# Second attention of a small vision tower: head products on alternating 64-row halves of the array, scores of two images in one matmul, spreading from 96 rows

### Which function is being tuned?

```python
latent = jnp.einsum('btc,rc->btr', hidden_states, basis_w)
core_sym = 0.5 * (core + core.T)
# head matrix M_h = core_sym + head_residual_h minus the mean residual of the heads
# scores[h] = (latent_q @ M_h) @ latent_k.T, scaled by 64 ** -0.5, causal over the 6 tokens
# softmax over the keys, times the values (16 channels a head), then o_w
```

### What was edited?

The latent's two copies now both serve. The head matrices are loaded twice, on rows 0 to 63 and 64 to 127, and formed on 128 partitions; head products take turns between the two row halves (pairs 0, 4, 1, 5, 2, 6, 3, 7, the second of each two on the lower rows with slot p = 1 of `latD`), and two that stand next to each other write to different banks. The copies' waits follow that order. A score matmul takes two images: 96 weight columns and 24 moving ones, so its 96 x 24 result holds each image's scores with its own keys (b = its number in the two) and with the other's. The mask, now 24 wide, sets the latter to -1e30. The softmax runs on 96 partitions with as many elements in each as before. Spreading has two weight sets, one for each image of the two: a matmul takes both head halves of the images b, 2 x 16 x (t+1) moving columns, and writes them where they stood before, which for one b is every other run of t+1 columns.

```diff
 CONS, CONS_N = offsets([("ident", P), ("headcol", KC * H8), ("mask", TP), ("mask_last", LASTW * NWIN),
-                        ("causal", T), ("slots", SW), ("spread", T * P), ("heads8", KC * P), ("mean", P)])
+                        ("causal", 4 * T), ("slots", SW), ("spread", 2 * T * P), ("heads8", KC * P), ("mean", P)])
...
-                for j in range(NP2):
-                    if j == 4:
+                for i in range(NP2):
+                    j, p = i // 2 + NP2 // 2 * (i % 2), i % 2
+                    rows = slice(p * R, (p + 1) * R)
+                    if j == NP2 - 2:
                         pe.wait_ge(s("vT_ready"), 2 * (g + 1))
                     mm(bank[4 * g + (0, 1, 3, 2)[j // 2]][:, (j % 2) * GT:(j % 2 + 1) * GT],
-                       heads[:, 2 * j:2 * j + 2, :], latT[:, g * GI:(g + 1) * GI, :], start=True, stop=True)\
+                       heads[rows, 2 * j:2 * j + 2, :], latD[rows, g * GI:(g + 1) * GI, p, :], start=True, stop=True)\
                         .then_inc(s("lt_done"), 1)
...
-                for i_ in range(GI):
+                for i_ in range(0, GI, 2):
                     im = g * GI + i_
-                    i = mm(bank[4 * g][0:NP2 * T, i_ * 2 * T:(i_ + 1) * 2 * T],
-                           ltT[:, im * T:(im + 1) * T, :], latD[:, im, :, :], start=True, stop=True)
+                    i = mm(bank[4 * g][0:AR, i_ * 2 * T:(i_ + 2) * 2 * T],
+                           ltT[:, im * T:(im + 2) * T, :], latD[:, im:im + 2, :, :], start=True, stop=True)
...
-                    for p in range(2):
-                        i = mm(bank[4 * g + 1 + t % 3][:, p * GT:p * GT + GI * (t + 1)], spread[:, t, :],
-                               att[0][:, g * GI:(g + 1) * GI, p, 0:t + 1], start=True, stop=True)
+                    for b in range(2):
+                        to = bank[4 * g + 1 + t % 3][:, 0:KC * GT].rearrange("p (k n) -> p k n", k=KC)
+                        to = to[:, :, 0:GI * (t + 1)].rearrange("p k (i b u) -> p k i b u", b=2, u=t + 1)[:, :, :, b, :]
+                        i = mm(to, spread[:, b, t, :],
+                               att[0][:, g * GI // 2:(g + 1) * GI // 2, b, :, 0:t + 1].rearrange("q i p u -> q p i u"),
+                               start=True, stop=True)
...
-                    dve.wait_ge(s("lt_done"), NP2 * g + 4 * n + 2)
+                    dve.wait_ge(s("lt_done"), NP2 * g + (3, 4)[n])
...
-                    act.wait_ge(s("lt_done"), NP2 * g + 4 * n + 4)
+                    act.wait_ge(s("lt_done"), NP2 * g + (7, 8)[n])
...
-        "heads": g["L1_attn_head_residual"].transpose(1, 0, 2), "core": g["L1_attn_core"],
+        "heads": twice(g["L1_attn_head_residual"].transpose(1, 0, 2)), "core": twice(g["L1_attn_core"]),
```

More of the change, by code:

```diff
@@ L45 @@
 NP2 = NH // 2
+AR = 2 * NP2 * T
 E8, FF, FC = 8, 1024, 8
@@ L164, in build @@
         xsum = carve(sums, 0, TILES, KX, WT)
-        tree = carve(sums, 0, NH // 2, R, parts=R)
+        tree = carve(sums, 0, NH // 2, R)
         small_row = sb("class_row_ln", [1, C])
@@ L202, in build @@
         ltT = carve(desk, o, TOK, NP2); o += NP2 * TOK
-        att = [carve(desk, o + i * 2 * TOK, IMAGES, 2, T, parts=NP2 * T) for i in range(2)]; o += 4 * TOK
+        att = [carve(desk, o + i * 2 * TOK, IMAGES // 2, 2, 2, T, parts=AR) for i in range(2)]; o += 4 * TOK
         vT = carve(desk, o, G, KC, GT); o += KC * TOK
@@ L206, in build @@
         prod = [carve(desk, o + i * KC * GT, KC * GT) for i in range(RING)]; o += RING * KC * GT
-        a_stat = carve(desk, o, 3, IMAGES * 2, parts=NP2 * T); o += 6 * IMAGES
+        a_stat = carve(desk, o, 3, IMAGES * 2, parts=AR); o += 6 * IMAGES
         assert o <= desk.shape[1], o
@@ L256, in build @@
             ("o_w", C), ("gate", E8))}
-        heads = w_of(layw, LAYW, "heads", NH, R, parts=R)
+        heads = w_of(layw, LAYW, "heads", NH, R)
         ident = w_of(cons, CONS, "ident")
@@ L260, in build @@
         mask_last = w_of(cons, CONS, "mask_last", parts=H8 * LASTW)
-        causal = w_of(cons, CONS, "causal", parts=NP2 * T)
+        causal = w_of(cons, CONS, "causal", parts=AR)
         slots = w_of(cons, CONS, "slots")
-        spread = w_of(cons, CONS, "spread", T, P, parts=NP2 * T)
+        spread = w_of(cons, CONS, "spread", 2, T, P, parts=AR)
         heads8 = w_of(cons, CONS, "heads8", KC, P, parts=H8)
@@ L1229, in _ @@
                                     bank[b][:, 0:2 * GT].rearrange("p (j n) -> p j n", j=2)).then_inc(s("lt_dve"), 1)
-            a3 = lambda i, g: att[i][:, g * GI:(g + 1) * GI].rearrange("p i a t -> p (i a) t")
+            a3 = lambda i, g: att[i][:, g * GI // 2:(g + 1) * GI // 2].rearrange("q i b p t -> q (i b p) t")
             st = lambda i, g: a_stat[:, i, g * GI * 2:(g + 1) * GI * 2]
-            bc = lambda v: v.unsqueeze(2).to_broadcast([NP2 * T, GI * 2, T])
+            bc = lambda v: v.unsqueeze(2).to_broadcast([AR, GI * 2, T])
+            a4 = lambda v: v.rearrange("q (i n) -> q i n", n=4 * T)
             def att_shift(g):
                 dve.wait_ge(s("att_scored"), g + 1)
-                tt(a3(0, g), bank[4 * g][0:NP2 * T, 0:2 * GT].rearrange("p (n t) -> p n t", t=T),
-                   causal.unsqueeze(1).to_broadcast([NP2 * T, GI * 2, T]), ALU.add).then_inc(s("att_chain"), 1)
+                flat_a = att[0][:, g * GI // 2:(g + 1) * GI // 2].rearrange("q i b p t -> q i (b p t)")
+                tt(flat_a, a4(bank[4 * g][0:AR, 0:2 * GT]),
+                   causal.unsqueeze(1).to_broadcast([AR, GI // 2, 4 * T]), ALU.add).then_inc(s("att_chain"), 1)
                 dve.wait_ge(s("att_chain"), 2 * g + 1)
@@ L1528, in _ @@
                 act.wait_ge(s("att_shifted"), g + 1)
[L1529 removed]
+                a1 = att[1][:, g * GI // 2:(g + 1) * GI // 2].rearrange("q i b p t -> q (i b p t)")
                 ac(a1, a1, ACT.Exp, scale=R ** -0.5).then_inc(s("att_exp"), 1)
@@ L1653, in _ @@
             pool.wait_ge(s("layw_in"), 16)
-            core = w_of(layw, LAYW, "core", parts=R)
-            coreT = w_of(layw, LAYW, "coreT", parts=R)
+            core = w_of(layw, LAYW, "core")
+            coreT = w_of(layw, LAYW, "coreT")
             nh = 1
@@ L1671, in _ @@
             hstep(pool.tensor_scalar(tree[:, 0, :], tree[:, 0, :], 1.0 / NH, None, ALU.mult))
-            hstep(pool.tensor_tensor(heads, heads, tree[:, 0:1, :].to_broadcast([R, NH, R]), ALU.subtract))
-            pool.tensor_tensor(heads, heads, core.unsqueeze(1).to_broadcast([R, NH, R]), ALU.add)\
+            hstep(pool.tensor_tensor(heads, heads, tree[:, 0:1, :].to_broadcast([P, NH, R]), ALU.subtract))
+            pool.tensor_tensor(heads, heads, core.unsqueeze(1).to_broadcast([P, NH, R]), ALU.add)\
                 .then_inc(s("heads_ready"), 1)
@@ L1716, in packed, with twice @@
     return out
+def twice(w):
+    return np.concatenate([w, w], 0)
 def constants():
@@ L1723, in constants @@
     mask_last = np.where(np.arange(LASTW * NWIN)[None] // NWIN == rows, 0.0, NEG)
-    jt = np.arange(NP2 * T)
-    causal = np.where(np.arange(T)[None] > (jt // NP2)[:, None], NEG, 0.0)
+    at = np.arange(AR)
+    im, jt = at // (NP2 * T), at % (NP2 * T)
+    late = np.arange(T)[None, None, None] > (jt // NP2)[:, None, None, None]
+    other = np.arange(2)[None, :, None, None] != im[:, None, None, None]
+    causal = np.where(late | other, NEG, np.zeros((1, 1, 2, 1)))
     chan = np.arange(P)
-    spread = (jt[:, None, None] == np.arange(T)[None, :, None] * NP2 + chan[None, None] // HD)
+    spread = (jt[:, None, None, None] == np.arange(T)[None, None, :, None] * NP2 + chan[None, None, None] // HD) \
+        & (im[:, None, None, None] == np.arange(2)[None, :, None, None])
     heads8 = np.arange(H8)[:, None, None] == (np.arange(KC)[:, None] * P + chan[None])[None] // DH
@@ L1767 @@
         "o_w": chunked(g["L1_attn_o_w"].T[perm]), "gate": chunked(g["L1_ffn_gate_w"].T),
-        "heads": g["L1_attn_head_residual"].transpose(1, 0, 2), "core": g["L1_attn_core"],
-        "coreT": g["L1_attn_core"].T, "bo_row": np.tile(g["L0_attn_b_o"], (P, 1)),
+        "heads": twice(g["L1_attn_head_residual"].transpose(1, 0, 2)), "core": twice(g["L1_attn_core"]),
+        "coreT": twice(g["L1_attn_core"].T), "bo_row": np.tile(g["L0_attn_b_o"], (P, 1)),
         "ob_row": np.tile(g["L1_attn_o_b"], (P, 1))})
```

### What does the profiler show before the change?

The page is one execution under the profiler, slowest core; times in us unless marked ns, Lnnn a source line. Parts: engine busy times, 40 slices in busy tenths (PEclk is TensorE's granted clock), DMA queues, the critical chain, the costliest instruction groups (busy, mean ns, idle before and its releaser), DMA issues.

```text
span 279.7 us, 4102 instructions
## 1 busy us (share of the span) xinstructions
PE 252.7 (90%) x1467; PEld 194.5 (70%) x1467; DVE 154.4 (55%) x392; ACT 66.8 (24%) x166; POOL 67.9 (24%) x130
## 2 busy tenths in 40 slices
PE   6999999998999899789579899979989599999994
PEld 4888888975798677677457799856558454555562
DVE  1476767567685554459947444554358962621212
ACT  1134424235754422113010340000000003301200
POOL 0254434330222210199334100001017060000000
PEclk9999999999999887689989995555579979999999
DMA  6567754999400047980000000000000000676002
GB/s 196 160 223 225 223 177 117 415 404 428 187 1 2 0 111 243 425 348 2 0 1 0 2 0 2 0 0 0 0 0 4 1 0 0 231 294 227 2 0 56
DMA packets 8626, 32.94 MB, mean 118 GB/s; under 512 B 1056, under 2 KB 2848, under 8 KB 6432
## 3 DMA queue, kind: packets, MB, share of 16 engines
q1 hardware_dynamic: 8608, 32.70, 32.6%
HBM read 32.30 MB, written 0.39 MB: 117 GB/s over the span
## 4 chain that ended last, share of the span: by engine, by line
PE 70%; DVE 19%; issue 3%; ACT 2%; POOL 2%; DMA 1%; SPq 1%; DVEq 0%; POOLq 0%
PE bank L372 15%; PE bank L816 5%; PE bank L790 5%; PE bank L660 5%; DVE desk L1153 3%; PE bank L731 3%; PE bank L362 3%; PE bank L538 3%; PE bank L716 3%; PE bank L824 3%; PE bank L761 3%; PE bank L516 2%; PE bank L492 2%; PE bank L651 2%; PE bank L708 2%
## 5 line engine op out<-in xcount | busy, mean ns | idle before, releaser
L372 PE MATMUL bank<-desk,attic 118*126 118x256 f32 x190 | 43.9, 379 | 1.4 <-DMA desk<-conv_w 1.4
L362 PE MATMUL bank<-zeros 128*128 128x256 f32 x142 | 41.6, 442 | 1.1 <-POOL small L1562 1.1
L372 PEld LDWEIGHTS bank<-desk,attic 118*126 118x126 f32 x190 | 34.4, 188 | 6.2 <-DMA desk<-conv_w 1.8
L362 PEld LDWEIGHTS bank<-zeros 128*128 128x128 f32 x142 | 30.0, 221 | 7.0 <-issue 1.2
L1569 POOL TENSOR_SCALAR small<-small 96x2 f32<-96x2 f32 (+2 forms) x15 | 3.4, 226 | 87.5 <-DVE small L1142 77.7
L660 PE MATMUL bank<-layw,desk 128*96 128x256 f32 x48 | 16.7, 514 | 5.7 <-DVE desk L1194 3.6
L1493 ACT ACTIVATE desk<-bank 128x384 f32<-128x384 f32 x8 | 3.9, 491 | 62.3 <-PE bank L644 62.3
L660 PEld LDWEIGHTS bank<-layw,desk 128*96 128x96 f32 x48 | 10.1, 221 | 11.4 <-DVE desk L1194 4.2
L857 DVE BATCH_NORM_STATS2 small<-desk 126x6 f32<-126x256 f32 x19 | 8.1, 426 | 17.2 <-ACT desk L1390 17.1
L870 DVE TENSOR_REDUCE window_sums<-attic 118x70 f32<-118x630 f32 (+1 forms) x19 | 14.8, 784 | 4.3 <-DMA attic<-patches 3.8
L1390 ACT ACTIVATE desk<-bank 126x256 f32<-126x256 f32 x19 | 7.3, 384 | 40.3 <-PE bank L372 40.3
(11 more groups left out here) (189 smaller groups left out, 458.9 us busy)
## 6 DMA issues: line engine op xcount, KB each, us to landing
resident_experts<-experts SPq DMA_DIRECT2D x10, 1024.0 KB, 14.8
attic<-experts SPq DMA_DIRECT2D x6, 1024.0 KB, 10.3
attic<-patches SPq DMA_DIRECT2D x19, 315.0 KB, 2.9
layw<-layer_w SPq DMA_DIRECT2D x1, 2760.0 KB, 11.8
desk<-tokenizer_w SPq DMA_DIRECT2D x4, 576.0 KB, 4.5
attic<-bias SPq DMA_DIRECT2D x8, 256.0 KB, 4.5
cons<-constants SPq DMA_DIRECT2D x1, 692.0 KB, 5.5
desk<-conv_w SPq DMA_DIRECT2D x5, 128.0 KB, 3.1
```

The source lines that it names most:

```text
L362: mm(bank[b][:, 0:C], zeros[:, 0:P], zeros[:, :], start=True, stop=True)
L372: i = mm(conv_bank[j][0:TP, 0:C], xt[j][0:KP, k, :], convw[0:KP, k, :], start=(k == 0), stop=(k == KX - 1))
```

### How long did it take before?

| | |
|---|---|
| median of 3 runs | 280.37 us (278.83 to 283.74) |
| the profiled execution | 281.46 us |
| its span, first to last instruction | 279.7 us |
| PE / DVE / ACT / POOL busy | 252.7 / 154.4 / 66.8 / 67.9 us |
| granted TensorE clock, mean over the span | 0.896 |
| second attention (L708 to the last L660) | 159.5 to 204.7 us |

### What was predicted before the run?

TensorE, at 1.2 GHz, was taken to bound the second attention. Terms -2.0 - 1.0 - 2.7 - 1.9 = -7.6 us from 281.46 gave 273.9, put at 273.4 us; range 269.5 to 280.0.

### Did it help?

The kernel now needs 3.9% less time.

| | before | changed |
|---|---|---|
| median, first measurement | 281.37 us (278.83 to 283.74, 4 runs) | 269.52 us (269.44 to 270.0, 4 runs) |
| ratio | | 0.961 (95%: 0.954 to 0.969) |
| profiled execution, its span | 281.46 us, 279.7 us | 270.0 us, 268.1 us |
| mean granted TensorE clock of that execution | 0.896 | 0.936 |
| first head product to the end of group 1's output projection | 45.2 us | 33.5 us |

The account below looks back on a forecast made before the run.

Parts of the forecast that it names:

- Head products: Second attention's head products: pairs on different row halves overlap, so scores begin earlier, -2.0 us.
- Rival 1: Head products: row halves don't overlap, so 0 there and 276.5 us in all; chance 15%.
- Scores: Score matmuls: 32 of 96 weight columns replace 64 of 48; -1.0 us, between +0.9 and -2.1.
- the two times that I had bounded it by: Clock's fall during scores: at 168.1 us, gain 2.1, or 3.2 us after scores begin, gain 0.3.
- The third bound: Scores: clock falls before 165 us, so 64 records of about 150 ns lose 0.9 us.
- rival 3: Clock in the second attention falls early and stays low, +0.9 for scores, 277.7 us; chance 8%.
- Switch waits: Spreads: 96-row matmuls end ten weight-load waits of 0.27 us beside 128-row ones, -2.7 us.
- rival 2: Spreads: the weight-load waits stay, coming from something other than row count, 278.5 us; chance 10%.
- Gapped outputs: Spreads: outputs that skip every other run of t+1 floats cost nothing, 0 us.
- rival 4: Spreads: gapped outputs slow them, 283.0 us at half pace; 5% mild form, 7% slow one.
- Clock's return: Group 1's output projection: clock back at 2.4 GHz before it, halving its 3.73 us, -1.9 us.
- Hidden: Larger constants load, later layer weights and POOL's head sums on 128 partitions stay off the path, costing nothing.

Follow-up runs that it names:

- e1: Changed kernel with all sixteen head products on the upper 64 rows; 273.15 us, 0.992 of the kernel before.
- e6: Kernel before with only the head products alternating between the two row halves; 276.37 us, ratio 0.995.
- e2: Kernel before with its spreads contracting 96 rows, the added 48 being zeros; 273.83 us, ratio 0.998.
- e5: Changed kernel measured again without edit, beside the kernel before; 269.69 us, ratio 0.978.
- e12: Changed kernel measured again without edit, on another chip; 268.31 us, 0.975 of the kernel before.
- e8: Changed kernel, three warming matmuls behind scores removed, two put among scores, one ahead of each group 0 spread from the third; 267.17 us, 0.973 of before.
- e11: Kernel before with one warming matmul ahead of each of group 0's spreads from the third on; 289.93 us, ratio 1.053.
- e9: Changed kernel with one warming matmul ahead of each of group 0's spreads from the third on; 269.94 us, 0.986 of before.

### Why was the prediction right, and where it was off?

Faster by over 2% was the likeliest case, and the range holds the time, if only just: 269.52 us, with 269.5 as its low end. One of the four runs (269.44) lies under it, so that it holds is partly luck; other executions of the kernel before as the base would have moved the sum. Term by term, in the profiled executions:

- **Head products -2.0:** -2.17. First product to first score is 3.22 us, and ACT's copies are the last to come. Rival 1 (no overlap) falls with the 2.87 us of 32 records, and e1 and e6 give the same 2.2.
- **Scores -1.0:** -1.28. 64 records of 85 ns at 2.4 GHz and 160 at 1.2, as priced by weight columns: 4.4 us before the clock fell, 2.2 after. The clock fell between the two times that I had bounded it by. (The third bound was worked out wrong: 64 records of 150 ns are 9.6 us, 1.7 over the 7.86 of before and not 0.9, so rival 3 would have come to 278.5.) The warming behind them is 0.13 us shorter.
- **Switch waits -2.7:** gone everywhere, so rival 2 falls. One stood at the start of group 0's spreading (from the warming to the projection 7.77 us, now 7.48: -0.29). Nine stand in group 1, some -2.4 at 0.27 each; e1's period of 1.7 us for 2.25, at 1.2 GHz, bears that price out.
- **Gapped outputs 0:** right, rival 4 falls. The four records of t = 4 in group 1, 160 columns each, take the same time at 2.4 GHz in the changed kernel (runs of 5 floats with gaps, the first row) and in e2 (no gaps, the second):

```profile
186.30 0.58 PE bank L736 x4
```

```profile
189.81 0.58 PE bank L732 x4
```

  At 1.2 GHz the first twelve records of group 0 took 2.52 us, 210 ns each: the load price of 213. The Trainium skill (PSUM — Partial Sum Buffer, Specifications (TRN2)) says that patterns that aren't contiguous slow matmuls significantly. These rows don't agree, and the measurement decides.
- **Clock's return -1.9:** this is the step that failed, in size. I let the clock come back only for group 1's output projection, because I expected a gap-free run of group 1's spreads to bring it back. That projection took 1.98 instead of 3.73 us, -1.75, as booked. But the clock was back 6.9 us ahead of it, right behind group 0's projection, and group 1's spreads and warming matmuls ran at 2.4 GHz too. Their stretch fell from 13.83 us (187.14 to 200.97) to 7.79, that is -6.04; without the nine switches -3.6 are left. The clock's return measured -3.6 - 1.75, about -5.3 us, where -1.9 stood. With the other terms that makes the stage's -11.7. Nor is the place of the return fixed: in e5 and e12 the clock was back at 174.2 and 172.2 us, early in group 0's spreading, and low once more from 181.0 to 184.4 and from 179.0 to 182.4, and the stage took 32.7 us in both. So no gap-free run of group 1's spreads was needed. Rival 3 was wrong on both counts: the clock did not fall before 165 us, and it came back.
- **Hidden -0:** right. The constants came faster than estimated, 1085 KB, not the 1094 of the sum, in 6.9 us (8.7 was worked out), the layer weights 13.0 us after their issue:

```profile
layw<-layer_w SPq DMA_DIRECT2D x1, 2760.0 KB, 13.0
...
cons<-constants SPq DMA_DIRECT2D x1, 1085.0 KB, 6.9
```

What none of the terms held is that the base itself moves. The sum went against one execution with 58 us at half clock; other runs of the kernel before have as little as 38 and take 272 us. Against the 276.1 us of the kernel before on the chip of e1 to e8 the gain is 6.4 us, under the sum of 7.6, and 2.8 to 4.7 are there at equal clock. That is less than the 6.3 of products, scores, warming and switches together; e6 has 2.8, by its line, from the row halves alone. Where the rest goes stays open. It is not that DVE now ends group 1's stretch: from the last spread to the projection it is 1.56 us in the changed kernel and 1.56 in the kernel before (199.41 to 200.97), at either clock. New at the higher clock is a wait of 0.40 us for DVE ahead of L645 (187.27). And the switch waits were measured at 1.2 GHz alone; e2, which closes them, is no faster than the kernel before at equal clock.

### To carry to other kernels

Where matmuls of 48 and of 128 rows alternate, the next weight load waited after each change between them at 1.2 GHz (some 0.27 us on the path), and in three traces the clock stayed low through such a stretch. Widening the narrow ones to 96 rows, if only with zeros (e2), took the waits away and shortened the time at half clock here, though its time can't be told from that of the kernel before. Read the granted clock of many runs before a forecast is set against one of them: here a single us at half clock was worth 0.42 us, and the runs of one kernel differed by 27 us of it. A warming matmul is no sure gain: four of them cost 15 us between 48-row matmuls, two did not hold the clock among the scores, and elsewhere none made a difference that these runs settle.

### What did the runs show that I had not expected?

- Two 64-row matmuls on different row halves overlap almost fully: 32 records in 2.87 us against 5.46 on one half (e1), a factor of 1.9.
- The clock fell during the scores in every profiled execution, 1.9 us (e2) to 5.5 us (e8) after their start, whether 256-column matmuls stood among them or not.
- With added matmuls that were to keep it up, the clock was low for 44 us (e11, 168.0 to 212.4 us; 37.5 in the kernel before). With the same ones among 96-row spreads it was back at 173.4 (e9), and low once more from 180.3 to 183.7.
